# Sums of squares from a second, row-wise copy of the other rows, taken by ScalarE's accumulator

### What is the reference?

```python
xn = layernorm(x)                              # x: 4 x 2048 x 4096
qkv = xn @ w_attn + b_attn                     # 32 heads of 128, causal, ALiBi
att = softmax(q k^T / 128 + bias) v @ w_proj + b_proj
d = softmax(xn @ centroids.T / 0.1)            # 64 clusters, over ALL 8192 rows
hits = d > 0.01
cluster_sel = any(hits, axis=0)                # needs every row of every batch entry
ffn = where(any(hits, 1)[:, None] & cluster_sel[assignments], xn @ weight.T + bias, 0)
out = x + att + ffn
```

### What was edited?

The host gives the other rows a second time, by rows (`x_rows`). SyncE's queue loads them in quarters of 128 x 1024 float32 (512 KB) into two buffers; ScalarE squares each in place and its accumulator writes the sum per row. The group sums on VectorE, the split into two bf16 parts and the eight matmuls over partitions go away. The transposed copy is still loaded, for the scores.

```diff
-            b.sq = [sb(f"sq{i}_{s}", [128, 1024], BF16, e) for s in range(2)]
+            b.xr = [sb(f"xr{i}_{s}", [128, 1024], F32, e) for s in range(2)]
...
-            b.part = sb(f"part{i}", [128, 512], F32, e)
-            b.p_hi = sb(f"p_hi{i}", [128, 512], BF16, e)
-            b.p_lo = sb(f"p_lo{i}", [128, 512], BF16, e)
...
+            def load_quarters(n0, n1):
+
+                for n in range(n0, min(n1, 4 * r.nct)):
+                    if n >= 2:
+                        sp.wait_ge(c_sq, n - 1)
+                    sp.dma_start(out=b.xr[n % 2][:],
+                                 in_=x_rows[n // 4, :, n % 4 * 1024:(n % 4 + 1) * 1024]).then_inc(q_ld[n % 2], 16)
+
+
+            load_quarters(0, 2)
             for a in range(NH - 1):
+                load_quarters(8 * a + 2, 8 * a + 6)
                 store_o(a)
+                load_quarters(8 * a + 6, 8 * a + 10)
...
-                    po.wait_ge(c_sq, 4 * c)
...
-            def squares(c):
-                pe.wait_ge(c_hl, 2 * c + 2)
-                c0 = c % 2 * 256 + NCL + 1
-                for q in range(8):
-                    p = b.p_hi if q < 4 else b.p_lo
-                    ins = pe.matmul(c_ps[:, c0:c0 + 1], p[:, q % 4 * 128:(q % 4 + 1) * 128], ones[:, 0:1],
-                                    start=(q == 0), stop=(q == 7), skip_group_check=True)
-                ins.then_inc(c_ms, 1)
...
-                        if s == s0 + 9:
-                            squares(c)
...
-            def sums(c, q):
-
-                dv.wait_ge(c_sq, 4 * c + q + 1)
-                dv.reduce_sum(b.part[:, q * 128:(q + 1) * 128], b.sq[q % 2][:].rearrange("p (k t) -> p t k", k=8),
-                              axis=AX.X).then_inc(c_pt, 1)
-                if q == 3:
-                    dv.wait_ge(c_pt, 4 * c + 4)
...
-                    dv.tensor_copy(b.p_hi[:], b.part[:]).then_inc(c_hl, 1)
-                    dv.wait_ge(c_hl, 2 * c + 1)
-                    dv.tensor_tensor(b.p_lo[:], b.part[:], b.p_hi[:], ALU.subtract).then_inc(c_hl, 1)
...
+                dv.wait_ge(c_sq, 16 * g + 16)
+                chain(dv.reduce_sum(cst[:, 8:12], ssq[:].rearrange("p (j q) -> p j q", q=4), axis=AX.X))
...
-                        if s0 < s < s0 + 8 and (s - s0) % 2 == 1:
-                            sums(c, (s - s0) // 2)
-                        if s == s0 + 10:
+                        if s == s0 + 8:
                             tile(c)
...
             def square(c, q):
-                if q == 0:
-                    ac.wait_ge(x_ld, 16 * (c + 1))
-                if 4 * c + q >= 2:
-                    ac.wait_ge(c_pt, 4 * c + q - 1)
-                ac.activation(b.sq[q % 2][:], b.xc[:, q * 1024:(q + 1) * 1024], AF.Square).then_inc(c_sq, 1)
+                n = 4 * c + q
+                ac.wait_ge(q_ld[n % 2], 16 * (n // 2 + 1))
+                if q == 0 and c >= 4:
+                    ac.wait_ge(c_var, c // 4)
+                ac.activation(b.xr[n % 2][:], b.xr[n % 2][:], AF.Square,
+                              accum_out=ssq[:, n % 16:n % 16 + 1]).then_inc(c_sq, 1)
```

More of the change, by code:

```diff
@@ L129, in build_program @@
     x_cent = nc.dram_tensor("x_cent", [56, 128, NKC * 128], F32, kind="ExternalInput").ap()
+    x_rows = nc.dram_tensor("x_rows", [56, 128, DM], F32, kind="ExternalInput").ap()
     w_all = nc.dram_tensor("w_all", [160, 128, NKC * 128], F32, kind="ExternalInput").ap()
@@ L196, in build_program @@
         cst = sb("cst", [128, 32], F32)
+        ssq = sb("ssq", [128, 16], F32)
         bnst = sb("bnst", [128, 48], F32)
@@ L311, in build_program @@
         c_mm = sem("c_mm")
+        q_ld = [sem(f"q_ld{s}") for s in range(2)]
         c_sq = sem("c_sq")
-        c_hl = sem("c_hl")
-        c_ms = sem("c_ms")
-        c_pt = sem("c_pt")
         c_rd = sem("c_rd")
@@ L799, in tile @@
                 dv.wait_ge(c_mm, len(r.scored) + c + 1)
-                dv.wait_ge(c_ms, c + 1)
                 dv.tensor_copy(draw[:, j * NCL:(j + 1) * NCL], c_ps[:, c0:c0 + NCL])
-                dv.tensor_copy(cst[:, 4 + 2 * j:6 + 2 * j], c_ps[:, c0 + NCL:c0 + NCL + 2]).then_inc(c_rd, 1)
-            def sums(c, q):
-                dv.wait_ge(c_sq, 4 * c + q + 1)
-                dv.reduce_sum(b.part[:, q * 128:(q + 1) * 128], b.sq[q % 2][:].rearrange("p (k t) -> p t k", k=8),
-                              axis=AX.X).then_inc(c_pt, 1)
-                if q == 3:
-                    dv.wait_ge(c_pt, 4 * c + 4)
-                    if c > 0:
-                        dv.wait_ge(c_ms, c)
-                    dv.tensor_copy(b.p_hi[:], b.part[:]).then_inc(c_hl, 1)
-                    dv.wait_ge(c_hl, 2 * c + 1)
-                    dv.tensor_tensor(b.p_lo[:], b.part[:], b.p_hi[:], ALU.subtract).then_inc(c_hl, 1)
+                dv.tensor_copy(cst[:, 4 + j:5 + j], c_ps[:, c0 + NCL:c0 + NCL + 1]).then_inc(c_rd, 1)
             def batch_var(g):
                 dv.wait_ge(c_rd, 4 * g + 4)
-                ms = cst[:, 4:12].rearrange("p (j v) -> p v j", v=2)
-                chain(dv.tensor_tensor(cst[:, 12:16], ms[:, 0, :], ms[:, 0, :], ALU.mult))
-                dv.scalar_tensor_tensor(cst[:, 12:16], ms[:, 1, :], 1.0 / DM, cst[:, 12:16],
+                dv.wait_ge(c_sq, 16 * g + 16)
+                chain(dv.reduce_sum(cst[:, 8:12], ssq[:].rearrange("p (j q) -> p j q", q=4), axis=AX.X))
+                chain(dv.tensor_tensor(cst[:, 12:16], cst[:, 4:8], cst[:, 4:8], ALU.mult))
+                dv.scalar_tensor_tensor(cst[:, 12:16], cst[:, 8:12], 1.0 / DM, cst[:, 12:16],
                                         ALU.mult, ALU.subtract).then_inc(c_var, 1)
@@ L1213 @@
             "xoT": xoT.reshape(NKC, 128, LO),
+            "x_rows": np.ascontiguousarray(rest.reshape(56, 128, DM)),
             "x_cent": np.ascontiguousarray(rest.reshape(56, 128, NKC, 128).transpose(0, 3, 2, 1)
```

### What does the profiler show before the change?

How to read it: one execution, slowest core, us unless ns; L and a number is a source line. 1 busy time by engine, 2 the same in 40 slices (tenths; PEclk the granted TensorE clock), 3 DMA queues, 4 the chain that set the end, 5 groups by cost and what they waited for, 6 DMA issues and landing times.

```text
span 3436.6 us, 57237 instructions; the slowest of 8 cores (3408.3 to 3436.6 us)
## 1 busy us (share of the span) xinstructions
PE 3163.3 (92%) x20003; PEld 1778.9 (52%) x20196; DVE 1629.0 (47%) x2654; ACT 940.0 (27%) x1665; POOL 369.3 (11%) x700
## 2 busy tenths in 40 slices
PE   2799999989998999899999999999999999999999
PEld 2555455545555555455555555555455555555555
DVE  5556666676666665766566656443222221111111
ACT  3334443444333433333333333222111110000000
POOL 0010111111011101110110111001011111111110
PEclk8899999999999999999999999999999999999999
DMA  6454544454445454545554554337766667766664
GB/s 188 112 90 77 92 77 84 76 92 78 80 78 92 76 83 78 84 77 89 79 83 77 90 79 68 56 61 190 185 138 138 138 136 152 136 141 134 138 138 99
DMA packets 162477, 357.41 MB, mean 104 GB/s; under 512 B 18704, under 2 KB 47376, under 8 KB 154896
## 3 DMA queue, kind: packets, MB, share of 16 engines
q0 software_dynamic: 100224, 226.54, 42.9%
q1 hardware_dynamic: 61968, 127.12, 11.5%
HBM read 527.65 MB, written 52.43 MB: 169 GB/s over the span
## 4 chain that ended last, share of the span: by engine, by line
PE 77%; DVE 12%; issue 6%; DMA 2%; ACT 2%; SPq 1%; DVEq 0%; ACTq 0%
PE g_ps L517 69%; DVE rec L870 5%; DVE part L807 3%; PE o_ps L603 2%; PE s_ps L587 2%; PE c_ps L623 1%; DMA xh<-x_ln 1%; ACT sq L1077 1%; DVE p_hi L813 1%; DMA y_st<-fb 1%; SPq L375 1%; DVE p_lo L815 1%; DVE eb L847 1%; DVE bnst L767 1%; DMA cstage<-cent_t 0%
## 5 line engine op out<-in xcount | busy, mean ns | idle before, releaser
L517 PE MATMUL g_ps<-xn_lo,w_b 128*128 128x384 bf16 (+1 forms) x6080 | 1184.0, 346 | 10.5 <-ACT fb L1069 7.0
L517 PE MATMUL g_ps<-xn_lo,w_a 128*128 128x384 bf16 (+1 forms) x6080 | 1182.3, 345 | 4.0 <-issue 0.7
L517 PEld LDWEIGHTS g_ps<-xn_lo,w_b 128*128 128x128 bf16 x6144 | 586.6, 98 | 470.7 <-issue 20.3
L517 PEld LDWEIGHTS g_ps<-xn_lo,w_a 128*128 128x128 bf16 x6144 | 585.6, 98 | 461.5 <-issue 10.5
L1057 ACT ACTIVATE eb<-s_ps,btab 128x128 bf16<-128x128 f32 (+2 forms) x944 | 404.7, 460 | 789.6 <-PE o_ps L603 450.1
L807 DVE TENSOR_REDUCE part<-sq 128x128 f32<-128x1024 bf16 x224 | 425.8, 1911 | 37.8 <-ACT sq L1077 36.6
L853 DVE TENSOR_TENSOR acc<-acc,eb 128x384 f32<-128x384 f32 (+2 forms) x576 | 282.4, 490 | 185.8 <-ACT eb L1057 127.1
L453 POOL DMA_DIRECT2D w_a<-w_all x320 | 169.8, 531 | 1467.0 <-PE g_ps L517 1444.2
L453 POOL DMA_DIRECT2D w_b<-w_all x320 | 169.7, 531 | 1362.3 <-PE g_ps L517 1314.3
L870 DVE RECIPROCAL rec<-m_ps 128x384 f32<-128x384 f32 (+1 forms) x96 | 270.7, 2820 | 59.1 <-PE m_ps L611 59.1
L603 PE MATMUL o_ps<-eb,vb 128*128 128x384 bf16 (+3 forms) x672 | 205.5, 306 | 97.7 <-DVE eb L847 97.7
(11 more groups left out here) (89 smaller groups left out, 1426.8 us busy)
## 6 DMA issues: line engine op xcount, KB each, us to landing
w_a<-w_all POOLq DMA_DIRECT2D x320, 256.0 KB, 5.7
w_b<-w_all POOLq DMA_DIRECT2D x320, 256.0 KB, 5.9
xc<-x_cent POOLq DMA_DIRECT2D x56, 1024.0 KB, 10.4
xh<-x_ln SPq DMA_DIRECT2D x40, 512.0 KB, 5.7
y_st<-fb SPq DMA_DIRECT2D x32, 640.0 KB, 7.1
fb<-y_st SPq DMA_DIRECT2D x32, 640.0 KB, 4.8
xres<-xoT SPq DMA_DIRECT2D x64, 192.0 KB, 3.7
outT<-fb SPq DMA_DIRECT2D x64, 192.0 KB, 3.3
```

The source lines that it names most:

```text
L517: ins = pe.matmul(g_ps[jb % 2][:, 0:128 * n], wring[t % 2][:, kc * 128:(kc + 1) * 128], src[:, kc, c0:c0 + 128 * n], start=(kc == 0), stop ...
```

### What were the times without the change?

| what | us |
|---|---|
| median of three runs (lowest, highest) | 3436.61 (3436.05, 3494.76) |
| the profiled execution / its span on core 6 | 3438.74 / 3436.6 |
| spans of the even cores | 3428.0, 3429.2, 3431.4, 3436.6 |
| spans of the odd cores | 3409.7, 3408.3, 3409.9, 3408.5 |
| core 6: PE / DVE / ACT busy | 3163.3 / 1629.0 / 940.0 |
| core 6: squares on ACT (L1077), 224, mean of one | 236.1, 1.054 |
| core 6: group sums on DVE (L807), 224, mean of one | 425.8, 1.911 |
| core 6: PE waits ahead of L633, from 400 to 2100 us | 54.0 in 24 waits |
| core 7: PE waits ahead of L633, from 400 to 2100 us | 9.6 in 22 waits |
| core 6: PE waits ahead of L603 for DVE (L847), 400 to 2100 us | 84.6 in 49 waits |

### What was expected?

The prediction took TensorE to bound the loop, helpers costing only where it waits. Odd cores: 9.3 + 2.8 - 1.7 = 10.4 us, times 24 = 250 us, on 3409; it predicted 3640 us, range 3560 to 3710.

### Did it help?

The edit cost 7.2% of the run time.

The changed kernel takes 1.0717 times the time of before, 95% interval 1.0692 to 1.0741: 3679.8 us and 3682.6 us against 3431 to 3437 us. (The median of all four timed runs, 3913.59 us, has two in it in which one die ran at a lower clock on all its cores; every comparison here leaves such runs out.)

A forecast was written before the change was run, and what follows sets the result against it.

The forecast's parts named there:

- From the denominator to the issue of the load: Odd cores, core 7's times: denominator ends at 1046.6, reciprocal and product near 1050.3, late load issued near 1050.4 us.
- The landing: Odd cores, late quarter load behind the head's last store: data arrive 5.7 us after the issue.
- The stand: Odd cores, ahead of job 9 at step 36: TensorE waits some 9 to 10 us in each of 24 turns.
- The clock: Odd cores' TensorE: idle time lowers its clock, 0.3 us lost per idle one, 2.8 us more a turn.
- What the change saves: Group sums and square matmuls with their waits removed: about 1.7 us a turn on odd cores, 3.5 on even.
- The even cores: Blocked from step 24 to 27, needed by step 32: waiting 5 to 6 us a turn, 3.5 saved, end near 3500.
- The strongest doubt about the forecast: Queue order never holds ScalarE up, eviction has slack; even cores keep 28 x 3.5 us: 3340 us; over 2% faster: 0.03.

### Why was the prediction right?

The prediction gave 3640 us, in a range of 3560 to 3710; the kernel took 3680 and 3683. The main cause is the one it named: in SyncE's queue two of the new row loads (the late quarters) stand behind the store of a head's last output tiles, which waits for VectorE's division in step 35 of an odd core's turn, while ScalarE wants the first of them in step 30. ScalarE works in order, so it cannot evict job 7, and TensorE cannot start job 9. In the trace of an odd core TensorE waits 253.6 us for that eviction, in 24 waits (stands), where it had none before. With nothing but that store moved behind the loads, the kernel took 3371 us, 1.9% less than before, and every one of these waits was gone. The Trainium skill bears the middle step out in "TensorE: Matmul & The Clock Gate", section "Architectural detail: the array is 16× 32×32, not 1× 128×128", by the rule that ScalarE's queue is strictly first in, first out; the trace agrees, with an eviction that starts at 1068.95 us, 0.09 us after the accumulator read of the square ahead of it started, though job 7 had ended 16.6 us earlier, by 1052.3, where job 8 starts.

Step by step, per turn of an odd core:

- *From the denominator to the issue of the load: 3.8 us forecast (1046.6 to 1050.4), 3.95 measured* (1056.97 to 1060.92). Rows of before held it, once the group sum ahead of the division was taken off.
- *The landing: 5.7 us forecast, 6.2 measured* on average over the 24 turns (4.3 to 7.5); a little too small. The 5.7 came from loads of the same size in another stage, and the median of all the new loads is lower (4.7). But these two are issued 5 us behind a load of 1024 KB of the next tile. With that tile load held back they took 5.1 us. Cut to 64 KB they still took 4.1 us at this place, where the median of such loads is 2.6; in the last turn, which has no tile load ahead, 2.0, and at full size 4.3. The Trainium skill, in "DMA: Bandwidth & Descriptors", section "Rules for kernel authors", says that transfers issued from different engines run on the same 16 DMA engines and interleave; the trace agrees, by these 6.2 us with the tile load beside them and 5.1 without.
- *The stand: 9 to 10 us forecast, 10.6 measured* (253.6 / 24). This is the term that was most too small. The forecast's own times give 10.0 (TensorE out of work at 1047.8, eviction done at 1057.8), and its sum took 9.3.
- *The clock: 2.8 us forecast, 2.6 measured.* An odd core's TensorE is busy for 3291.5 us in the changed kernel and for 3228.7 with the store moved, with the same 21475 matmuls: 62.8 us in 24 turns, 57 of them in the 32 matmuls right behind each stand, which take 7.7 us on average, not 5.36. With unused matmuls put into the stand 56.2 us of busy time came back. That the idle time was the cause is shown; that the size came out so near has some luck in it, as it was scaled from the first stretch, whose idleness has another shape.
- *What the change saves: 1.7 us forecast, 1.7 measured*: with the store moved, an odd core took 3368.4 us against 3408.5, 40.1 us in 24 turns.

The terms of a turn forecast 10.4 us, 250 in all; 272.5 were measured (3681.0 - 3408.5). Added to 3409 the 250 give 3659, not the 3640 that were put down; no reason is given for the 19 us between, and the sum was nearer to the 3681 measured. Against the kernel with the store moved, an odd core loses 312.6 us: 62.8 of slower matmuls and 249.8 of idle time, which is the 253.6 of stands less about 4 of other waits.

The even cores were forecast near 3500 us and took 3575 to 3581; this did not set the end, but three sizes in it were wrong. (As on the odd cores, the late quarters wait behind the store; here ScalarE then holds up the eviction of job 6, and TensorE stands ahead of job 8.) The stand was 8.8 us (245.8 / 28), not 5 to 6: there the next tile's load is issued 1.4 us ahead of the late quarters, and they take 8.9 us on average. In the last turn, which has no tile load ahead, they took 4.2 to 6.0 us and the stand was 4.1 to 5.9; with the tile load held back in all turns the stand was 4.8 (135.7 / 28), below the forecast. The falling clock was not counted at all; it cost 66.6 us of busy time, 2.4 a turn (3198.7 us on core 6 against 3132.1 with the store moved). In the other direction the saving was 6.1 us a turn, not 3.5: with the store moved, core 6 took 3266.9 us against 3436.6. The forecast had counted TensorE's waits ahead of the square matmuls, but not those ahead of the attention output for a VectorE that was behind with its group sums, though the table of before lists them: 97.7 us over the whole of before, 25.4 with the store moved.

The strongest doubt about the forecast was that the eviction has slack enough. It has some, and not enough: in the stand shown of the changed kernel ScalarE reached the square at 1050.1 (1067.90 - 17.77), and TensorE had work until 1058.3 (1069.66 - 11.39), so 8.2 us were hidden of 17.8.

### What carries over to other kernels?

Before a load is added to a queue, write down for each entry of the queue when its wait ends and when its data are wanted; a load that stands behind a store inherits the store's wait. Here four entries in the other order turned 7% slower into 2% faster. Then take the landing from what else is on the DMA engines at that moment and not from the median of the run, average it over all turns (one stand of 7.0 us, where the average was 6.2, put two later expectations of time off), and count the clock that an idle TensorE loses. A change that relieves an engine off the path may be right even when the whole kernel gets slower: look for the one wait that was added before giving up the idea.

### What did the runs show of the hardware?

- ScalarE's square with its accumulator takes 1055 ns on 1024 float32 columns, as much as the plain square of 1024 bf16 columns took before (1054), and its accumulator read comes as an instruction of its own, of 0.2 us.
- Issued 5 us behind a load of 1024 KB, a load of 64 KB took 4.1 us on average over the 24 turns of core 1, against 6.0 for one of 512 KB; in the last turn, without such a load ahead, the two took 2.0 and 4.3. So an eighth of the bytes took 1.9 us less at the one place and 2.3 less at the other, and the load of 1024 KB ahead cost each some 2 us.
- The clock's fall outlasts the idle time that caused it: behind the 24 stands of core 7 (8.7 to 12.0 us) 32 matmuls took 6.7 to 8.2 us, 7.7 on average, where 5.36 is the time at the full clock. A shorter stand gave little of it back: with the tile load held back core 0 had stands of 4.8 us on average, and the 32 matmuls behind them still took 7.2, against 7.7 behind its stands of 8.9.
